# Attention units rearranged: q and k copied whole to SBUF before they are split, statistics spread over three units

**Profiler page.** The page is one execution under the profiler, slowest core; times in us unless marked ns, Lnnn a source line. Parts: engine busy times, 40 slices in busy tenths (PEclk is TensorE's granted clock), DMA queues, the critical chain, the costliest instruction groups (busy, mean ns, idle before and its releaser), DMA issues.

```text
span 658.4 us, 18958 instructions
## 1 busy us (share of the span) xinstructions
PE 481.7 (73%) x6235; PEld 332.7 (51%) x6235; DVE 516.5 (78%) x2562; ACT 312.5 (47%) x602; POOL 335.4 (51%) x332
## 2 busy tenths in 40 slices
PE   2344699998468999999999986888722899996000
PEld 1334588886335555555555544555422688875000
DVE  6889788887779898989899976988647688888412
ACT  1011588886235555555555552444301688884000
POOL 2677775264375454545455112046777400277773
PEclk9999999998869999999999997788855899998555
DMA  9951465663918171727262625001111455575432
GB/s 264 363 155 50 121 201 171 156 168 99 301 43 272 44 250 56 235 69 226 73 219 74 193 66 192 1 27 49 53 49 55 140 140 145 157 197 143 121 79 64
DMA packets 107231, 90.21 MB, mean 137 GB/s; under 512 B 11026, under 2 KB 99475, under 8 KB 106771
## 3 DMA queue, kind: packets, MB, share of 16 engines
q1 hardware_dynamic: 72850, 59.86, 29.6%
q0 software_dynamic: 8192, 16.79, 9.1%
q10 hardware_dynamic: 26112, 12.59, 6.6%
HBM read 47.25 MB, written 41.94 MB: 135 GB/s over the span
## 4 chain that ended last, share of the span: by engine, by line
PE 44%; DVE 28%; POOL 9%; issue 9%; DMA 3%; ACT 3%; SPq 1%; DVEq 1%; ACTq 0%; POOLq 0%
PE banks L1524 12%; DVE by_token L795 7%; PE banks L1535 5%; POOL by_token L486 5%; PE banks L1512 4%; POOL rows_by_expert L541 3%; PE banks L1458 3%; PE banks L1314 2%; PE banks L1450 2%; PE banks L1290 2%; PE banks L1264 2%; DVE by_token L919 2%; PE banks L1239 1%; DVE mparts L800 1%; PE banks L1220 1%
## 5 line engine op out<-in xcount | busy, mean ns | idle before, releaser
L795 DVE CUSTOM_DVE_ANT_0 by_token<-banks,konst_sb 128x128 f32<-128x128 f32 (+1 forms) x512 | 147.0, 352 | 8.8 <-PE banks L1214 7.8
L541 POOL DMA_INDIRECT rows_by_expert<-by_token,posi x120 | 118.4, 987 | 56.7 <-issue 35.2
L628 ACT ACTIVATE pT<-banks 128x1536 f32<-128x1536 f32 x64 | 92.8, 1450 | 48.2 <-PE banks L1292 48.2
L1524 PE MATMUL banks<-xT,pT 128*64 128x128 f32 x1536 | 107.8, 284 | 2.3 <-DVE gT L1132 1.9
L486 POOL DMA_INDIRECT yg<-results_by_tile,tilepos x64 | 61.7, 964 | 77.8 <-PE banks L1292 33.2
L729 ACT ACTIVATE pT<-w_experts 128x384 f32 x192 | 90.0, 516 | 23.1 <-PE banks L1535 7.1
L486 POOL DMA_INDIRECT by_token<-results_by_tile,tilepos x64 | 61.1, 954 | 69.3 <-DMA results_by_tile<-ysb 50.1
L1524 PEld LDWEIGHTS banks<-xT,pT 128*64 128x64 f32 x1536 | 84.4, 139 | 19.0 <-issue 18.4
L1535 PE MATMUL banks<-pT,gT 128*64 128x128 f32 x768 | 59.6, 276 | 4.1 <-DVE ysb L1146 4.1
L1146 DVE TENSOR_TENSOR ysb<-banks,w_experts 128x128 f32<-128x128 f32 x192 | 46.6, 283 | 14.7 <-issue 10.9
L622 ACT ACTIVATE mT<-banks 128x256 bf16<-128x256 f32 x64 | 24.5, 383 | 68.7 <-PE banks L1239 68.7
(11 more groups left out here) (159 smaller groups left out, 1020.6 us busy)
## 6 DMA issues: line engine op xcount, KB each, us to landing
xt<-rows_by_expert SPq DMA_DIRECT2D x192, 64.0 KB
results_by_tile<-ysb ACTq DMA_DIRECT2D x96, 128.0 KB
q_stack<-q_by_part SPq DMA_DIRECT2D x8, 1024.0 KB, 6.5
k_stack<-k_by_part SPq DMA_DIRECT2D x8, 1024.0 KB, 6.7
q_by_part<-q_parts SPq DMA_DIRECT2D x16, 384.0 KB, 3.0
k_by_part<-k_parts SPq DMA_DIRECT2D x16, 384.0 KB
x_resident<-in_x SPq DMA_DIRECT2D x8, 256.0 KB, 5.3
w_experts<-in_w_gu SPq DMA_DIRECT2D x1, 2048.0 KB, 10.1
```

The source lines that it names most:

```text
L541: pool.indirect_dma_start(out=rows_dram, out_offset=bass.IndirectOffsetOnAxis(ap=posi[:, c:c + 1], axis=0), in_=rows_of(f, q)[:, i, :], in ...
L628: nc.scalar.activation(pT[:, s % 2, :], banks[:, 3:6, :].rearrange("p a q -> p (a q)"), ACT.Exp, scale=SCALE).then_inc(a_exp, 1)
L795: last = nc.vector.tensor_tensor_reduce(masked[:, (3 * g + qt) * P:(3 * g + 2 * qt + 1) * P], of, lag, 1.0, NEG * NEG_BELOW, ALU.add, ALU. ...
L1524: last = nc.tensor.matmul(bank[2 + k % 2][h * HALF:(h + 1) * HALF, at:at + P], w_tile[:, 2 * k + i, which * F + h * HALF:which * F + (h + ...
```

**Old kernel.**

- median of 3 runs: 658.8 us (658.15 to 659.61)
- profiled execution, its span: 660.26 us, 658.4 us
- busy share PE / DVE / ACT / POOL: 73% / 78% / 47% / 51%
- largest share of the chain that ended last: PE 44%, DVE 28%
- 222 to 255 us (33 us): busy PE / DVE / ACT / POOL: 30.66 / 29.44 / 18.54 / 17.09 us
- the same stretch: granted clock, DMA share: 1.00, 0.46

**Computes.**

```python
x = x + 0.5 * ffn(layernorm(x))        # 16 experts, top 2, 4096 tokens of 128 channels
x = x + attn(layernorm(x))             # below
x = x + 0.5 * ffn(layernorm(x))

def attn(x):                           # x: 16 x 256 x 128, 16 heads of 8 channels
    q, k, v = split(x @ W_attn + b_attn)
    att = where(causal, q @ k.T / sqrt(8), -inf)
    y = softmax(att) @ v
    return y @ W_proj + b_proj
```

**Modification.** q and k now leave bank 7 in one float32 copy by ScalarE (`take`); `high` and `split_rest` then work from SBUF, and TensorE waits for the copy alone. The places of the steps in a period change: k is made in u0 (before u1), v in u1 (u4), q in u5 for the pair after (before u0 of the next period), the rows of x are transposed in u4 (u5). Statistics (u3 before) are in u1, their aggregation in u2, `normalise` in u3 (u4), still ahead of `add_attention`. `divide` stands ahead of the splits. GpSimd works in a new order: k's parts, root, q's parts, all three operations of `combine` in a row at the period's end, and the eight gathers in between, paced by the units. q of pair 1 is made ahead of the first unit.

```diff
+            def take(which, x, at=7):
                 act.wait_ge(a_made[which], x + 1)
+                beyond_first(act, a_low[which], x)
+                nc.scalar.activation(rest[which][:, :], bank[at][:, :], ACT.Identity).then_inc(a_taken[which], 1)
+
+            def high(which, x):
+                act.wait_ge(a_taken[which], x + 1)
                 beyond_first(act, a_spread[which], x * 48)
-                nc.scalar.activation(parts[which][:, 0, :], bank[at][:, :], ACT.Identity).then_inc(a_high[which], 1)
+                nc.scalar.activation(parts[which][:, 0, :], rest[which][:, :], ACT.Identity).then_inc(a_high[which], 1)
...
-            def split_rest(which, x, at=7):
+            def split_rest(which, x):
                 dve.wait_ge(a_high[which], x + 1)
-                beyond_first(dve, a_low[which], x)
-                nc.vector.tensor_tensor(rest[which][:, :], bank[at][:, :], parts[which][:, 0, :], ALU.subtract).then_inc(a_rest[which], 1)
+                nc.vector.tensor_tensor(rest[which][:, :], rest[which][:, :], parts[which][:, 0, :], ALU.subtract).then_inc(a_rest[which], 1)
...
# VectorE, unit
-                if steps.q is not None:
-                    split_rest(0, steps.q)
-                if steps.k is not None:
-                    split_rest(1, steps.k)
                 if steps.divide is not None:
                     divide(steps.divide)
+                if steps.q_rest is not None:
+                    split_rest(0, steps.q_rest)
+                if steps.k_rest is not None:
+                    split_rest(1, steps.k_rest)
                 if steps.combine is not None:
                     stats(steps.combine)
+                if steps.moments:
+                    moments()
...
# TensorE
-                for step, sem_read in ((steps.q, a_rest[0]), (steps.k, a_rest[1]), (steps.v, a_vs), (steps.x, a_xT)):
+                for step, sem_read in ((steps.q, a_taken[0]), (steps.k, a_taken[1]), (steps.v, a_vs), (steps.x, a_xT)):
...
-                pe.wait_ge(a_xT, 2)
+                project(0, 1)
+                pe.wait_ge(a_taken[0], 2)
...
# Steps
         if v % 2 == 0:
             if j == 0:
-                self.q = pair(1)
+                self.k = pair(1)
             if j == 1:
-                self.k = pair(1)
+                self.v = self.k_rest = pair(1)
+                self.combine = pair(2)
+            if j == 2:
+                self.moments = pair(2) is not None
             if j == 3:
-                self.combine = pair(2)
+                self.normalise = pair(2)
         else:
             if j == 0:
-                self.v, self.normalise = pair(1), pair(2)
+                self.x = pair(2)
             if j == 1:
-                self.x = pair(2)
+                self.q = pair(2)
+            if j == 2:
+                self.q_rest = pair(2)
...
# GpSimd
+                    combine(2)
+                    parts_of(0, 1)
+
+                    for half in range(B // 2):
+                        n = 2 * GRP * half
+                        x, y = half + 1, half + 3
+                        paces = [(a_st, n + u) for u in (1, 3, 4, 5, 6, 7, 8, 8)]
+
+                        def move(those):
+                            if y < B // 2:
+                                gather_pair(y, those, paces)
+
+                        move(every[0:1])
+                        if x < B // 2:
+                            parts_of(1, x)
+                        move(every[1:2])
+                        if x + 1 < B // 2:
+                            root_of_pair(x + 1)
+                        move(every[2:5])
+                        move(every[5:6])
+                        if x + 1 < B // 2:
+                            parts_of(0, x + 1)
+                        move(every[6:8])
+                        if y < B // 2:
+                            combine(y)
```

More of the change, by code:

```diff
@@ L236, in build_block @@
         spare = sb("spare", [P, 1])
+        spare3 = sb("spare3", [P, 1])
         gu_last = by_token[:, 0:E * 2 * F]
@@ L332, in build_block @@
         a_made = [sem(f"a_{n}_made") for n in "qk"]
+        a_taken = [sem(f"a_{n}_taken") for n in "qk"]
         a_high = [sem(f"a_{n}_high") for n in "qk"]
@@ L568, in _ @@
                     gather_pair(2, every, [(s_y, 2 * PAIRS)] * len(every))
[L569 to L583, removed]
-                            root_of_pair(x + 1)
-                        if latest:
-                            gather_pair(x + 2, every[2:8], of_units)
+                    combine(2)
[12 more added lines that the diff above has]
+                        if x + 1 < B // 2:
+                            root_of_pair(x + 1)
+                        move(every[2:5])
[5 more added lines that the diff above has]
+                            combine(y)
                 else:
@@ L605, in evac_xT @@
                 nc.scalar.activation(xaT[:, :], bank[at][:, :], ACT.Identity).then_inc(a_xT, 1)
-            def high(which, x, at=7):
+            def take(which, x, at=7):
                 act.wait_ge(a_made[which], x + 1)
+                beyond_first(act, a_low[which], x)
+                nc.scalar.activation(rest[which][:, :], bank[at][:, :], ACT.Identity).then_inc(a_taken[which], 1)
+            def high(which, x):
+                act.wait_ge(a_taken[which], x + 1)
                 beyond_first(act, a_spread[which], x * 48)
-                nc.scalar.activation(parts[which][:, 0, :], bank[at][:, :], ACT.Identity).then_inc(a_high[which], 1)
+                nc.scalar.activation(parts[which][:, 0, :], rest[which][:, :], ACT.Identity).then_inc(a_high[which], 1)
             def evac_v(x, half, at=7):
@@ L646, in first_pair @@
                 if (t, k) == (TURNS - 1, 0):
-                    high(0, 0, 4)
+                    take(0, 0, 4)
+                    high(0, 0)
                 if (t, k) == (TURNS - 1, 1):
-                    high(1, 0, 5)
+                    take(1, 0, 5)
+                    high(1, 0)
                 if (t, k) == (TURNS - 1, 3):
@@ L664, in unit @@
                 if steps.q is not None:
+                    take(0, steps.q)
                     high(0, steps.q)
                 if steps.k is not None:
+                    take(1, steps.k)
                     high(1, steps.k)
@@ L676, in units @@
             def units():
+                take(0, 1)
+                high(0, 1)
                 evac_max(0, 0)
@@ L760, in stats, with moments @@
                 dve.wait_ge(a_comb, x + 1)
-                ch.mark(nc.vector.memset(spare[:, :], 0.0))
+                ch.mark(nc.vector.memset(spare3[:, :], 0.0))
                 for i in range(QUAD):
                     ch.mark(nc.vector.bn_stats(a_st6[:, i, :], row(x, i)))
+            def moments():
                 settle()
@@ L818, in parts_of_first @@
             def parts_of_first(which):
-                split_rest(which, 0, 4 + which)
+                split_rest(which, 0)
                 dve.wait_ge(a_rest[which], 1)
@@ L869, in units @@
                 row_max(0, 1)
+                split_rest(0, 1)
                 attention_units(unit)
@@ L1353, in first_pair @@
                 if (t, k) == (TURNS - 1, 2):
-                    pe.wait_ge(a_rest[0], 1)
+                    pe.wait_ge(a_taken[0], 1)
                     values(0, 4)
                 if (t, k) == (TURNS, 2):
-                    pe.wait_ge(a_rest[1], 1)
+                    pe.wait_ge(a_taken[1], 1)
                     pe.wait_ge(a_vs, 1)
@@ L1564, in __init__ @@
         self.q = self.k = self.v = self.x = self.sums = self.project = None
+        self.q_rest = self.k_rest = self.moments = None
         self.divide = self.add = self.combine = self.normalise = None
```

**Outcome.** Change in run time: +2.7%.

The changed kernel takes 677.52 us (674.12 to 681.76) against 659.21 us (657.55 to 660.51) for the kernel before on the same chip: 18.3 us more, ratio 1.0274 with a 95% interval of 1.0247 to 1.0302. The forecast was 654 us, 646 to 660. The profiled execution took 679.69 us, its span 677.8 us.

The account below looks back on a forecast made before the run. The prediction took TensorE and VectorE as both nearly full in attention, the loss lying in bank 7 handshakes: 1.4 us won less 0.7 us lost, over seven periods 5 us, 658.8 to 654 us, 8 in 10 between 646 and 660.

Parts of the forecast that it names:

- the release of bank 7: TensorE's maxima in u0 and u1 wait for ScalarE's copy, not VectorE's subtraction: 0.7 us twice a period, 1.4 us gained.
- the net of the TensorE and VectorE terms: In attention, 1.4 us won on TensorE less 0.7 us lost on VectorE: 0.7 us for seven periods, 5 us.
- it just fits: GpSimd's sum is ready before u1's statistics on VectorE: about 9 us in all against some 10 us.
- the rival: Attention: remainders wait for GpSimd, statistics for the sum; 3 us more a period, half on the path; 664 us; slower 0.16.

**Why the prediction was wrong.**

**The main cause.** Attention runs in periods of eight units, u0 to u7, one period for each pair of sequences. In each, GpSimd gathers the expert results of a later pair, weighs and adds them (the sum, which that pair's statistics on VectorE need), and makes the smaller parts of q and k. GpSimd got its order changed so that the last two of the eight gathers of a pair stand behind q's parts, and the pair's sum behind them. They are issued about the start of u0, and GpSimd then stands idle for 3.0 to 5.7 us until the weighing can begin; the sum (1.9 + 2.6 us or more) then falls into u1 and u2, exactly where the change had put the statistics, and ahead of k's parts. With nothing but these gathers moved ahead of q's parts and the last four paced sooner, the kernel took 659.56 us in place of 677.52; with the sooner paces but the old place, 676.71 us; with the gathers as late but the sum cut to 8 of 128 channels, 655.06 us (the kernel before: 658.55 to 659.61 us). So it is the late sum, and not the copy, the splits or the new places of the projections, which all stand in the two kernels without the loss. Why the gathers land late there is not shown: they are issued beside q's transfers, and whether they would land sooner without these was not tried.

**How a late sum costs time.** Against the kernel with the early gathers, the second to sixth periods are 18.2 us longer in sum: 13.8 us in u2, 5.9 in u3, 1.4 in u5 and 0.9 in u6, less 4.0 in u7, where the early sum costs its own. Two mechanisms show. First, the statistics wait for the sum in VectorE's order, in three of the five periods: 1.17, 4.52 and 1.18 us, 6.9 us in all. Second, VectorE's operations on SBUF last longer beside GpSimd's: in three periods k's remainder (float32, what its first part leaves) takes 1.77 us beside the additions, where it takes 0.68 in the others, and 1147 ns in the mean; q's, with no arithmetic of GpSimd beside it, takes 682 ns. Groups of VectorE of the kernel after (busy us, mean ns):

```profile
L806 DVE TENSOR_TENSOR k_rest<-k_rest,k_parts 128x512 f32<-128x512 f32 x7 | 8.0, 1147 | 0.0
...
L806 DVE TENSOR_TENSOR q_rest<-q_rest,q_parts 128x512 f32<-128x512 f32 x7 | 4.8, 682 | 0.0
```

With the sum cut short k's remainder takes 684 ns in the mean. That the operand's place matters shows in the first pair, where q's remainder meets the weighing. Timelines of GpSimd and VectorE, of the kernel before and then of the kernel before with the copy alone:

```profile
192.82 1.91 POOL L502 TENSOR_TENSOR yg<-yg,wts 128x1024 f32<-128x1024 f32 x1 [1.73 <-DMA yg<-results_by_tile,tilepos]
192.83 0.69 DVE L785 TENSOR_TENSOR q_rest<-banks,q_parts 128x512 f32<-128x512 f32 x1 [2.21 <-ACT q_parts L611]
```

```profile
194.19 1.91 POOL L503 TENSOR_TENSOR yg<-yg,wts 128x1024 f32<-128x1024 f32 x1 [1.68 <-DMA yg<-results_by_tile,tilepos]
195.01 1.63 DVE L794 TENSOR_TENSOR q_rest<-q_rest,q_parts 128x512 f32<-128x512 f32 x1 [2.99 <-ACT q_parts L618]
```

With one operand in PSUM it takes 0.69 us beside the weighing; with both in SBUF it takes 1.63 (one case of each). The Trainium skill, SBUF — State Buffer, "Who interferes with whom", says that a VectorE instruction with two SBUF inputs contends with a GpSimd instruction that reads SBUF, and one with at most one such input, outside certain fast modes, does not; the trace agrees, with 1.63 against 0.69 us.

k's parts also come behind the sum, but in these five periods TensorE waits only 1.4 us for k's stack, and with k's parts made ahead of the sum (and the statistics one unit later) the kernel was no faster (680.16 us).

In some periods TensorE's clock comes on top. Busy times by stretch of the kernel after (us, then busy us of PE, PEld, DVE, ACT and POOL, granted clock, DMA share, GB/s), from u2's stall on:

```profile
270.16:274.20 4.04, 2.86 (x46) 1.83 (x43) 0.05 (x2) 1.83 (x2) 3.80 (x3) 1.00 0.00 0
274.20:278.42 4.22, 0.86 (x9) 0.37 (x10) 4.12 (x28) 0.00 (x0) 3.74 (x4) 0.68 0.14 48
278.42:281.20 2.78, 2.78 (x24) 1.92 (x25) 2.71 (x22) 0.39 (x1) 1.04 (x1) 0.50 1.03 305
281.20:284.22 3.02, 3.02 (x38) 1.42 (x36) 1.71 (x7) 1.73 (x2) 1.00 (x1) 0.77 0.77 236
```

Behind 4.22 us in which it worked for 0.86, TensorE works at 0.50, the lower of its two levels (1.2 GHz), for 2.8 us: u3 takes 5.80 us there and TensorE is busy all through it, where it takes 4.51 in the kernel with the early gathers at a granted clock of 1.00. The period before is alike (5.46 us at 0.69). In the other three VectorE is busy for nearly all of u3 (5.30 of 5.44 us at the least), so there the clock does not account for its length.

**Right: the release of bank 7.** The forecast said that 0.7 us leaves the path in u0 and u1. With the steps rearranged u0 takes 3.78 us (4.39 before) and u1 3.95 (4.39), 1.05 us of the 1.4. But it was taken as a gain of the copy, and the copy alone gives none: 663.45 us against 658.55. The remainder, still in the same unit, stood behind two ScalarE operations. In the changed kernel it stands a unit later; that this is what brings the gain was not tried by itself.

**In part: the net of the TensorE and VectorE terms.** The forecast gave 1.4 us won and 0.7 us given back per period, 5 us in all. With the early gathers the second to sixth periods are 2.2 us shorter than before in sum, 0.4 us each in place of 0.7, and the whole kernel gains nothing (659.56 us), since its first period is 4.9 us longer. That the kernel with the sum cut short took 4.6 us less than before (655.06 against 659.61 us) comes near the 5 us partly by luck: it is also spared most of the sum, which the kernel before has to do.

**Wrong: "it just fits".** This is the step that failed. The forecast counted 1.6 us for the landing, 1.9 for the weighing and 2.6 for the additions, and said about 9 us in all against 10 until the statistics. The three terms make 6.1 us; what the rest is, it does not say. In the trace of the kernel after 4.25 us pass from the start of q's parts (259.07 us) to the end of the last gather's issue (263.32), which makes 10.35 us with the forecast's terms, and VectorE is ready for the statistics 10.6 us behind that start (269.64): an estimated margin of 0.2 us and not of 1. The landing was read from gathers that stood alone on GpSimd, where the wait was 1.6 us in most periods; behind q's parts and beside q's transfers it is 3.0 to 5.7 us. In the worst period it was 4.1 us longer than forecast and the weighing, beside VectorE's remainder, 0.5 us longer (2.41 us), 4.6 in all, and the statistics waited 4.52 us. So a term that was 1.4 to 4.1 us too small made the second to sixth periods 3.2 us longer each than before.

**Wrong: the rival's size.** The case in which the sum comes late and the remainders wait for GpSimd was named and put at 3 us a period, but half of it was taken to be hidden, which gave 664 us. Only k's remainder was held, by 1.1 us in three periods; q's took 682 ns throughout. But the time was 3.2 us a period longer where the forecast had 0.8: VectorE, busy for 29.44 of 33 us before, could hide little, and in two periods TensorE's clock came on top. The first period lost 5.5 us of its own (39.6 us long, 34.1 before): q's and k's parts of the first pair stand behind the whole sum there, and TensorE waits 4.78 us for k's stack. With the sum cut short this period is 33.5 us long. That term was not in the forecast at all.

**What to carry to other kernels.**

When an engine's order is changed, write down for each result it makes which engine needs it first and when, with the slack in microseconds, and take each transfer's time from rows where the same neighbours run, not from its quiet place. A prefetch belongs ahead of the work that waits for something else: issued first it costs its issue, issued last it delays all that hangs on it. Releasing a buffer by a copy brought nothing here while the copy's consumer kept its place on VectorE, and the copy turned an operation that GpSimd's work did not hold into one that it holds.

**What the runs showed of the hardware.**

- An indirect gather's data were waited for 1.6 to 1.7 us behind its last issue in four of the five periods of the kernel before (2.9 us in the fifth), and 3.0 to 5.7 us when it was issued right behind the transfers of q's parts.
- VectorE and GpSimd hold each other up: a remainder of 128 x 512 with both operands in SBUF took 1.63 us beside GpSimd's weighing, and 0.69 us with one of them in PSUM; a cast of 128 x 8 takes 0.17 us alone, 1.56 or 1.83 us beside GpSimd's weighing, and ends within 0.1 us of it; GpSimd's weighing took 2.41 us where it met VectorE's remainder and 1.9 elsewhere.
- After a stretch with 0.86 us of work in 4.22 us, TensorE's granted clock was 0.50 for 2.8 us, and the 16 matmuls of the weighing of values right behind took 1.33 us at 0.62, where they take 0.86 at 1.00.
